# Graph network on one core: edge rows scattered once in source order, and their sums made by TensorE within a later pass

**Profile.** The page is one execution under the profiler, slowest core; times in us unless marked ns, Lnnn a source line. Parts: engine busy times, 40 slices in busy tenths (PEclk is TensorE's granted clock), DMA queues, the critical chain, the costliest instruction groups (busy, mean ns, idle before and its releaser), DMA issues. The chain is left out here.

```text
span 21982.3 us, 148548 instructions
## 1 busy us (share of the span) xinstructions
PE 4774.0 (22%) x30182; PEld 4149.9 (19%) x30182; DVE 6911.8 (31%) x16401; ACT 1772.2 (8%) x6281; POOL 15097.0 (69%) x13304
## 2 busy tenths in 40 slices
PE   4444444444423333333320000000041000000002
PEld 4444444444412222222210000000031000000001
DVE  3333333333312222222241111111122444444444
ACT  1111111111100000000010000000021000000001
POOL 5888888888876666666657777777724666666664
PEclk8555555555555555555555555555576555555555
DMA  4444444444422222222231111111122222222222
GB/s 93 53 52 52 52 52 53 50 53 52 52 48 65 65 65 65 63 65 64 65 59 48 47 47 46 47 47 46 43 68 89 87 89 89 87 90 87 89 89 38
DMA packets 1456154, 1380.95 MB, mean 63 GB/s; under 512 B 777810, under 2 KB 1260924, under 8 KB 1455996
## 3 DMA queue, kind: packets, MB, share of 16 engines
q0 software_dynamic: 775408, 541.25, 17.1%
q1 hardware_dynamic: 662716, 736.98, 10.3%
q10 hardware_dynamic: 18000, 102.41, 1.1%
HBM read 762.18 MB, written 617.56 MB: 63 GB/s over the span
## 5 line engine op out<-in xcount | busy, mean ns | idle before, releaser
L500 POOL DMA_INDIRECT agg<-sums,ag_idx x3125 | 4984.9, 1595 | 1166.4 <-issue 1118.5
L534 POOL DMA_INDIRECT gat<-tab_t,gi x3125 | 3021.6, 967 | 1752.5 <-issue 928.0
L534 POOL DMA_INDIRECT gat<-tab_b,gi x3125 | 3014.6, 965 | 1752.6 <-issue 931.3
L534 POOL DMA_INDIRECT gat<-tab_x,gi x3125 | 3299.2, 1056 | 1100.9 <-issue 1061.1
L842 PE MATMUL bank<-at,same 128*128 128x64 f32 x6250 | 1882.7, 431 | 3281.7 <-issue 1057.3
L842 PEld LDWEIGHTS bank<-at,same 128*128 128x128 f32 x6250 | 1570.5, 311 | 3419.7 <-issue 1813.5
L908 PE MATMUL pair<-ident,tails 128*64 128x128 f32 (+1 forms) x20 | 4.9, 419 | 9304.2 <-DVE tails L1209 4931.4
L908 PEld LDWEIGHTS pair<-ident,tails 128*64 128x64 f32 (+1 forms) x20 | 3.0, 167 | 9305.2 <-DVE tails L1209 4931.6
L1302 DVE TENSOR_TENSOR run_sb<-p,gat 128x320 f32<-128x320 f32 x625 | 317.1, 507 | 3710.6 <-DMA gat<-tab_x,gi 3710.6
L1164 DVE TENSOR_TENSOR run_sb<-p,bank 128x320 f32<-128x320 f32 x625 | 304.9, 488 | 3177.7 <-remote 2346.6
L876 PE MATMUL bank<-ident,ub 128*128 128x128 f32 x1250 | 413.0, 434 | 3494.1 <-DVE ub L1192 2228.1
(11 more groups left out here) (263 smaller groups left out, 13806.5 us busy)
## 6 DMA issues: line engine op xcount, KB each, us to landing
edge<-start_rows SPq DMA_DIRECT2D x250, 800.0 KB
run<-run_sb SPq DMA_DIRECT2D x250, 800.0 KB
run<-run_sb SPq DMA_DIRECT2D x125, 900.0 KB
start_rows<-zeros ACTq DMA_DIRECT2D x125, 800.0 KB, 3.5
at<-in_edge_attr SPq DMA_DIRECT2D x125, 800.0 KB
tab_t<-trow SPq DMA_DIRECT2D x98, 512.0 KB, 2.6
agg<-sums,ag_idx POOLq DMA_INDIRECT x3125
gat<-tab_b,gi POOLq DMA_INDIRECT x3125
```

The source lines that it names most:

```text
L500: pool.indirect_dma_start(agg_d[r], rows(agg_d[r], ag_idx[:, k, r:r + 1]), sums[:, k, r, :], None, bounds_check=AGR - 1, oob_is_err=True, ...
L534: pool.indirect_dma_start(gat[:, k, s, 0:width], None, table, rows(table, gi[tp][:, s, k:k + 1])).then_inc(g_in[c][k], 16)
```

**Starting point.**

| | before |
|---|---|
| time, median of 3 runs | 19896.64 us |
| span of the profiled execution | 21982.3 us |
| GpSimd busy in it | 15097.0 us (69%) |
| VectorE busy | 6911.8 us (31%) |
| TensorE matmul busy | 4774.0 us (22%), loads 4149.9 us (19%) |
| ScalarE busy | 1772.2 us (8%) |
| DMA moved | 1380.95 MB, mean 63 GB/s |

**Reference program.**

```python
def _L0_gnn_ref(x, edge_index, W1, b1, W2, b2):      # EdgeConv, pass "b"
    src = edge_index[0]; dst = edge_index[1]
    x_i = x[dst]; x_j = x[src]
    h = jax.nn.relu(jnp.concatenate([x_i, x_j - x_i], axis=-1) @ W1 + b1)
    out = jax.ops.segment_max(h @ W2 + b2, dst, num_segments=x.shape[0])
    return jnp.where(jnp.isfinite(out), out, jnp.zeros_like(out))
def _L1_gnn_ref(x, edge_index, edge_attr, u, batch, W1, b1, W2, b2):
    src = edge_index[0]
    sums = jax.ops.segment_sum(edge_attr, src, num_segments=n_nodes)
    cnt = jax.ops.segment_sum(jnp.ones((edge_attr.shape[0],)), src, num_segments=n_nodes)
    v_e = sums / jnp.maximum(cnt, 1.0)[:, None]
    comb = jnp.concatenate([x, v_e, u[batch]], axis=1)
    return jax.nn.relu(jax.nn.relu(comb @ W1 + b1) @ W2 + b2)
```

**Change tried.** The attributes are no longer summed in phase a. VectorE first counts the edges of each source bucket (128 nodes, 98 buckets) in each chain. In phase a TensorE keeps a running position of each edge in an accumulating bank. GpSimd writes each edge row once, without addition, to that position of a table `perm` of 400,000 rows. A row has 72 numbers (288 bytes): the attributes, seven ones and, over one of them, the source number, written by ScalarE. The attribute rows are loaded in five transfers of 256-byte pieces each iteration, and a load waits for the scatters of two iterations earlier. In pass b each iteration loads six blocks of 640 sorted rows (184 KB each). VectorE compares, TensorE sums the rows of each bucket by five matmuls, and VectorE adds the sums to `side` and the counts to `cnt`. Stage 1 reads these from SBUF. The five tables, their zeroing and their loads are gone.

```diff
-    AGR = NP + P
+    NPAIR = T * PER
+    assert NPAIR >= CL + NT - 1 and E == CL * NC
...
-    agg_d = [scratch(f"agg{r}", (AGR, AGW)) for r in range(SUB)]
+    perm_d = scratch("perm", (E, KEY))
...
-            for r in range(SUB):
...
-                    n = min(COLS * F, flat.shape[1] - o)
-                    sp.dma_start(flat[:, o:o + n], zeros[:, 0:n]).then_inc(agg_z, 16)
...
             def load_attr(t, tp, first):
                 if not first:
-                    sp.wait_ge(a_red, t * KS - KS + 1)
-                sp.dma_start(at[tp][:].rearrange("p s k f -> p s (k f)"),
-                             chains(attr)[:, :, bass.ds(t * (KS * F), KS * F)]).then_inc(a_ld[tp], 16)
-            each_iteration(sp, load_attr)
+                    scattered(sp, t, tp)
+                for s in range(SUB):
+                    sp.dma_start(at[tp][:, s, :, 0:F], chains(attr)[:, s, bass.ds(t * (KS * F), KS * F)].rearrange(
+                        "p (k f) -> p k f", k=KS)).then_inc(a_ld[tp], 16)
...
+            blocks_d = perm_d.rearrange("(b p s) f -> p b s f", p=P, s=SUB)
+            def load_block(j, i):
+                at_block = sp.value_load(pair_i[0:1, 0, bass.ds(j, 1)], min_val=0, max_val=CL - 1)
+                sp.dma_start(blk[i][:].unsqueeze(1), blocks_d[:, bass.ds(at_block, 1)]).then_inc(p_ld[i], 16)
...
                 def body(t, tp):
+                    if c == "b":
+                        for i in range(PER):
+                            sp.wait_ge(p_mm, t * PER + (i - PER + 1))
+                            load_block(t * PER + i, i)
...
-            def agg_in(b, bp):
-                for r in range(SUB):
-                    sp.dma_start(ac[bp][:, r, :, :], node_tiles(agg_d[r][0:NP, :])[:, bass.ds(b * NB, NB), :]
-                                 ).then_inc(n_ac[bp], 16)
...
-            pool.wait_ge(agg_z, AGG_Z)
-            def scatter_add(t, tp, first):
+            def scatter(t, tp, first):
+                pool.wait_ge(a_ld[tp], t * (8 * SUB) + (16 * SUB if tp == 0 else 8 * SUB))
+                pool.wait_ge(a_col, t + 1)
+                pool.nop(nofuse=True)
                 for k in range(KS):
-                    n = t * KS + k
-                    pool.wait_ge(a_row, n + 1)
+                    pool.wait_ge(a_idx, t * KS + (k + 1))
                     pool.nop(nofuse=True)
-                    pool.wait_ge(a_idx, n + 1)
-                    pool.nop(nofuse=True)
-                    for r in range(SUB):
-                        if not (first and k == 0):
-                            pool.wait_ge(a_sc[r], n * 16)
-                            pool.nop(nofuse=True)
+                    for s in range(SUB):
                         pool.indirect_dma_start(
-                            agg_d[r], rows(agg_d[r], ag_idx[:, k, r:r + 1]), sums[:, k, r, :], None,
-                            bounds_check=AGR - 1, oob_is_err=True, compute_op=ALU.add).then_inc(a_sc[r], 16)
-            each_iteration(pool, scatter_add)
+                            perm_d, rows(perm_d, ag_idx[tp][:, k, s:s + 1]), at[tp][:, s, k, :], None,
+                            bounds_check=E - 1, oob_is_err=True).then_inc(a_sc[tp], 16)
+            each_iteration(pool, scatter)
...
-                    act.wait_ge(a_eq, n + 1)
-                    if not (first and k < 2):
-                        act.wait_ge(a_red, n - 1)
...
-                        if not first:
-                            act.wait_ge(a_idx, t * KS)
-                        stage_a(t + 1, 1 - tp)
+                if not first:
+                    act.wait_ge(a_idx, t * KS)
+                stage_a(t + 1, 1 - tp)
+                if not first:
+                    scattered(act, t + 1, 1 - tp)
+                key_column(t + 1, 1 - tp)
...
-            def reduce_cols(t, tp, k, early, first_ever):
-                q = (tp + k) % 2
-                n = t * KS + k
...
-                for s in range(SUB):
-                    o = s * AGW
-                    pe.matmul(bank[q][:, o:o + F], same[q][:, s, :], at[tp][:, s, k, :], start=True, stop=True)
-                    pe.matmul(bank[q][:, o + F:o + AGW], same_bf[q][:, s, :], ones_bf[:, 0:1], start=True, stop=True)
-                    pe.matmul(bank[3][:, s:s + 1], before[q][:, s, :], ones_bf[:, 0:1],
-                              start=True, stop=True)
-                    last = pe.matmul(hist, oh_lo[q][:, s, :], oh_hi[q][:, s, :], start=False, stop=False,
-                                     skip_group_check=True)
-                last.then_inc(a_red, 1)
+            acc = bank[3][:, 0:SUB * NT]
+            flat = lambda v: v.rearrange("p s h -> p (s h)")
+            pe.wait_ge(a_cnt, SUB * NT)
+            pe.matmul(bank[1][:, 0:SUB * NT], ones[:], flat(cntp[:]), start=True, stop=True).then_inc(a_sum, 1)
+            pe.wait_ge(a_base, 1)
+            pe.matmul(acc, ones[0:1, :], flat(base[0:1]), start=True, stop=False, skip_group_check=True
+                      ).then_inc(a_init, 1)
             def phase_a(t, tp, first):
-                pe.wait_ge(a_st, t * 6 + 6)
                 for k in range(KS):
-                    rank_rows(t, tp, k, first)
-                    if k:
-                        reduce_cols(t, tp, k - 1, first and k - 1 < 2, first and k == 1)
-                reduce_cols(t, tp, KS - 1, False, False)
+                    n, q = t * KS + k, (tp + k) % 2
+                    pe.wait_ge(a_oh, n + 1)
+                    pe.matmul(acc, up_bf[:], flat(oh_s[q][:]), start=False, stop=False, skip_group_check=True
+                              ).then_inc(a_pos, 1)
+                    pe.wait_ge(a_od, n * 2 + 2)
+                    for s in range(SUB):
+                        last = pe.matmul(hist, oh_lo[q][:, s, :], oh_hi[q][:, s, :], start=False, stop=False,
+                                         skip_group_check=True)
+                    last.then_inc(a_red, 1)
+                    pe.wait_ge(a_prod, n + 1)
+                    pe.matmul(acc, lo_bf[:], flat(oh_s[q][:]), start=False, stop=False, skip_group_check=True
+                              ).then_inc(a_adv, 1)
             each_iteration(pe, phase_a)
...
+            def bucket_sums(j, i, early):
+                pe.wait_ge(p_oh, j + 1)
+                if not early:
+                    pe.wait_ge(p_ac, j - 1)
+                for s in range(SUB):
+                    last = pe.matmul(pair[i % 2][:, 0:AGW], ohb[i % 2][:, s, :], blk[i][:, s, 0:AGW],
+                                     start=(s == 0), stop=(s == SUB - 1))
+                last.then_inc(p_mm, 1)
             def phase_b(t, tp, first):
                 for k in range(KS):
                     rows_T(t, tp, k, first and k < 2)
...
                         messages(t, tp, k - 1, first and k - 1 < 2)
                     elif not first:
                         messages(t - 1, 1 - tp, KS - 1, False)
+                    for i in SPREAD[k]:
+                        bucket_sums(t * PER + i, i, first and i < 2)
...
+            def count(b, first):
+                for i in range(NB):
+                    h = b * NB + i
+                    for s in range(SUB):
+                        if not (first and i == 0):
+                            v.wait_ge(a_cnt, h * SUB + (s + 1 - SUB))
+                        TS(hits[s][:], s_hb[:, s, 0:CL], hcol[:, bass.ds(h, 1)], 0.0, ALU.is_equal, ALU.add,
+                           accum_out=cntp[:, s, bass.ds(h, 1)]).then_inc(a_cnt, 1)
+            def side_rows(b):
                 v.wait_ge(l_b, b + 1)
                 TT(side[:, bass.ds(b * NB, NB), :],
                    pair[1][:, 0:NB * P].rearrange("p (c n) -> p c n", n=P)[:, :, 0:F],
                    spread_mid(b1_0[:], NB), ALU.add).then_inc(l_a, 1)
+            count(0, True)
+            side_rows(0)
+            with loop(v, 1, NBAT) as b:
+                count(b, False)
+                side_rows(b)
+            v.wait_ge(a_sum, 1)
+            link(v.tensor_copy(cntp[:], bank[1][:, 0:SUB * NT].rearrange("p (s h) -> p s h", s=SUB)))
+            link(v.tensor_reduce(ends[:, 0, :], cntp[:].rearrange("p s h -> p h s"), AX, ALU.add))
+            v.tensor_tensor_scan(ends[:, 1, :], ones[:, 0:NT], ends[:, 0, :], 0.0, ALU.mult, ALU.add).then_inc(ch_pre, 1)
+            link.n += 1
+            v.wait_ge(ch_pre, link.n)
+            link(TT(base[:, 0, :], ends[:, 1, :], ends[:, 0, :], ALU.subtract))
+            for s in range(1, SUB):
+                link(TT(base[:, s, :], base[:, s - 1, :], cntp[:, s - 1, :], ALU.add))
+            token().then_inc(a_base, 1)
             v.wait_ge(l_a, NBAT + 1)
             for i in range(2):
                 v.wait_ge(l_out[i], 16 + 8 * NBAT)
+            v.wait_ge(a_init, 1)
...
             def compare(t, tp, k, first):
                 q = (tp + k) % 2
                 n = t * KS + k
-                early = first and k < 2
-                v.wait_ge(a_bc, n + 1)
-                if not early:
```

(160 more changed lines are left out.)

154 lines of the change are left out of this document (73 added, 81 removed).

**Predicted.** The prediction took GpSimd's one-after-another indirect transfers to bound phase a. Its terms, 19897 - 1950 + 160 + 400 + 150 + 30 - 50, came near 18640 us; it predicted 18600 us, range 18250 to 19200.

**After the run.** The kernel now needs 7.7% less time.

| | before | after |
|---|---|---|
| time, median | 19895.16 us (4 runs, 19890.37 to 19903.27) | 18368.69 us (4 runs, 18367.62 to 18369.66) |
| ratio | | 0.9232, 95% interval 0.9219 to 0.9245 |
| span of the profiled execution | 21982.3 us; 19875.4 us in a second profile | 18363.4 us |

The change saves 1526 us. The first profile of before is 2087 us longer than the timed runs.

A forecast was written before the change was run, and what follows sets the result against it.

The forecast's parts named there:

- GpSimd bounds the phase, and the plain scatter costs what the one already there costs: Phase a: GpSimd's serial transfers bound it; scatters fall from 1.90 to 1.28 us each, removing about 1950 us over 3125.
- contention and late loads: Phase a: 0.05 us given back for each scatter, 160 us, as 256-byte attribute loads must wait for older scatters.
- the two terms: Phase a: about 1950 us removed by plain scatters, and 160 us given back for contention and late loads.
- The count costs 400 us, nearly all ahead of the first scatter: Before phase a: 490 VectorE instructions of 625 elements, estimated at 0.81 us each, add 400 us.
- Pass b loses 150 us through a longer chain that GpSimd waits for: Pass b: added compares, adds and matmuls lengthen the ScalarE and VectorE chain behind 0.53 ms of GpSimd waits; 150 us allowed.
- TensorE has room: Pass b: TensorE can take the added work, as its f32 loads are busy a small part of the time.
- Opening, pair tables and drains 30 us: Outside the main phases: opening, pair tables and drains together add 30 us.
- stage 1 -50 us: Stage 1: four additions of 0.63 us in each of 14 batches and the table loads go, about 50 us back.
- The way to the other side: Phase a: DMA engines limit scatters above 1.90 us, pass b gains 400 us of waits; about 20600 us; chance of slower 0.06.

**Why the prediction was right, and where its terms missed.**

**The main cause** is the addition in the indirect transfer (an indirect transfer is one whose 128 row addresses come from a table of indices; GpSimd issues them all). GpSimd issues 3125 scatters of 128 rows one after another, nothing else bounds that phase, and each took 1.55 us (median) with the addition and 0.97 us without it. With it, each is 128 packets of one row and 16 small ones; without it, 16 packets of eight rows and the same small ones. In the old kernel with only the addition left out, everything else kept, the phase fell from 5942 to 4187 us. In the new kernel with the addition put back it rose from 4063 to 5869 us. The change as a whole took 1879 us from the phase and gave back 281 us for the count and 105 us in pass b, and node stage 1 saved 38 us. The time fell by 1526 us to 18369 us. The forecast's terms add up to 18637 us, a saving of 1260, which it rounded to 18600. Against the second profile's saving of 1512 us the 252 us of difference are three costs set too high (phase a by 89 us, count and opening by 150, pass b by 45), less 32 us in small terms.

**GpSimd bounds the phase, and the plain scatter costs what the one already there costs: right.** The forecast was 1.28 us for each, from the 0.972 us and 0.305 us of issue of the plain scatter that the kernel before already had, with 0.05 us more for contention and late loads. The measured pace is 4062.8/3124 = 1.30 us. The net of the two terms was -1790 us and is -1879 us. The allowance was too large: the mean scatter is 996 ns, and no scatter waited for a load or an index. Of the 1879 us the addition alone is 1755. The other 124 us came with the rest of the change: with the addition alone left out the mean scatter was 1035 ns, with the whole change 996 ns. It lies in the scatters that ran beside an instruction of VectorE. They took 199 us more than scatters without one in the first case, and 68 us more in the second. So of the contention and late loads that the forecast allowed for, the contention was there and the late loads were not.

**The count costs 400 us, nearly all ahead of the first scatter: the size was off.** VectorE spends 391 us on it, 0.80 us for each, which is close. The forecast had 400 us, and 30 us more for opening, pair tables and drains. The opening grew by 281 us, since VectorE's waits of before, 98 us for ScalarE among them, are now filled by it.

**Pass b loses 150 us through a longer chain that GpSimd waits for: this step failed, and that its size came near is luck.** It rested on 0.53 ms of waits among 2000 gathers, read from one profiled execution whose span was 2087 us above the timed runs. A second profile of the same kernel shows 17 us of such waits in the whole pass. The pass did grow, by 105 us, but by another way: the gathers became longer, 1002 ns in place of 968. With the bucket work left out they took 973 ns and the kernel 18271.6 us, 97 us less than with it. The lengthening is in the gathers that ran beside VectorE: 2071 of 3125, at 1030 ns in the mean, where the quiet ones took 946 ns and none over 982. Without the bucket work 1926 ran beside VectorE, at 989 ns.

**TensorE has room: right, but narrower than told.** Its matmuls are busy for 3157 of 4070 us in pass b, 78%, where the old pass had 1460 of 3970, 37%. Its weight loads, on whose small share the forecast rested, are busy for 2829 us of 4070, 70%, where they had 1199 of 3970, 30%. GpSimd waited 4 us for other engines in the whole pass.

**Opening, pair tables and drains 30 us, stage 1 -50 us: small sizes off.** The stretch from the last scatter to the first gather of pass b is 136.0 us against 136.6 before, and node stage 1 with its carry lost 38 us. Passes c and d, which the change does not touch, differ by 15 and 3 us.

**The way to the other side did not happen.** By it the DMA engines would have become the limit of the phase with 256-byte pieces and rows of 288 bytes. In the steady part of the phase their share is 0.26, where it was 0.42 in the kernel before, and all of GpSimd's idle time in it is issue.

**What to carry to other kernels.**

Where one engine issues thousands of small indirect transfers, count its transfers and its time for each: one flag on them, the addition, was here worth 0.58 us of 1.88 to 1.90. Writing rows plainly to sorted places and adding them later on engines that have room is worth a second table, if the pass that takes the sums has the same engine as its limit; look there at what the added work does to the length of that engine's instructions, not only at its waits. Here every gather of pass b over 1.0 us had VectorE at work beside it. And compare the span of a profile with the timed runs before reading waits from it: where it is 10% longer, as here, its phases can still be right (phase a, 5935 against 5942 us) while waits of 0.8 ms in others are not the kernel's own.

**What the runs showed of the hardware that was not expected.**

The addition costs GpSimd, not only the DMA engines: 0.58 us more for each transfer of 128 rows, at 65 numbers a row in the old form and at 72 in the new. It also cuts the transfer into packets of one row, 144 packets in place of 32, and doubles the DMA engines' share of the phase (0.42 against 0.22 in the old form).

A gather was longer only with VectorE at work beside it; block loads alone lengthened none that the records show. In pass b after, all 776 gathers over 1.0 us had a tensor instruction of VectorE beside them. The 1054 without one stayed at or under 0.982 us.

The granted clock of TensorE did not show in the durations. With the same matmuls in pass b, the kernel before had a granted clock of 0.50 (1.2 GHz) and the one after without bucket work 1.00 (2.4 GHz); the matmuls were busy for 1460 us of 3970 and for 1458 us of 3980. The ends of matmuls in a profile are modelled, but the engine that waits for them agrees: ScalarE's copy started 0.458 us (median) after the start of the last matmul that it waits for, in both. The clock had fallen in the old phase a, where TensorE was 44% busy with matmuls. It stayed up in the new one, where TensorE was 23% busy, and in the new pass b, where it was 78% busy:

```profile
600.00:4500.00 3900.00, 886.87 (x4195) 419.48 (x4195) 1938.74 (x2999) 84.32 (x480) 2986.15 (x3000) 1.00 0.26 79
```

Why it fell in the old phase a and not in these two no run shows.

Zeroing a table of 115 MB ahead of phase a delayed the first scatter by only 191 us. While it ran the transfers reached 414 GB/s, and the part of it that no other work covered was one wait of 191 us.
